# Attention on eight cores: the values' product once per four key tiles with 512 columns, in place of two steps with 256

## The chip, the cores and the metric

One Trainium2 chip, all eight cores, one launch. Every core runs the same program on its own 128 tokens, with the tokens rotated so that its own stand first. The metric is the device time in microseconds of the slowest core.

## What is computed

A transformer block with modulated layer norms on 1024 tokens of width 256. The part that matters here is the attention, with 16 heads of width 16 on 4 groups of keys and values:

```python
qkv = x @ Wqkv + bqkv
q, k, v = jnp.split(qkv, [D, D + KV], axis=-1)
...
scores = jnp.einsum('bqhd,bkhd->bhqk', q, k) / HD
prob = jax.nn.softmax(scores, axis=-1)
out = jnp.einsum('bhqk,bkhd->bqhd', prob, v).reshape(b, s, D)
return out @ Wout + bout
```

Ahead of it stand a layer norm, a scale and a shift; behind it the gated residual, a second norm and eight dense experts (gate and up, down), weighted by a router that keeps two of them per token.

## The kernel before, in words

**Tiling.** A core has 128 queries and all 1024 keys, in 8 tiles of 128 keys. A unit is one group g of 4 heads, so there are 4 units. A score step (`unit_scores`, L956) multiplies one key tile with the 4 heads x 128 queries of a unit: 128 keys by 512 columns in one PSUM bank, of which three take turns (3, 4, 5). Unit 0 is done in two parts of two heads each, with 256 columns. ScalarE reads the bank and writes the exponentials to `probs` (L475), four tiles (a quad) per buffer, three buffers.

**Values.** `values` (L959 to L975) multiplies a quad of exponentials with the values. Its four products use 32 columns of the array each: tile j of the quad goes to partitions 32j to 32j+31 of bank 6 (L971), so all four run side by side, and each of the four partition groups holds a sum over its own tiles. The operands are float32, and a float32 product is two records of TensorE in the trace, where a score, whose operands have the reduced type fp32r, is one. A unit has two quads (parts): the first opens the sum, the second closes it. Before the change a call does one half of the 512 columns (two of the four heads), so there are 16 calls with four products each. ScalarE copies bank 6 to SBUF once per unit (`attention_out`, L483). TensorE transposes that (`head_rows`, L981, the step "norm"), and VectorE sums the four partition groups (L677), takes the reciprocal of the denominators (L679) and multiplies (L681).

**Maxima.** Ahead of its exponentials each unit needs the row maxima of its heads: `head_scores` (L925) computes scores for one head in two halves with 512 columns, and VectorE reduces each (L668). When a unit's heads are done, VectorE joins the halves (L702) and splits the maximum into a high and a low part in the query operand (L706, L708). TensorE transposes that operand (`shift_rows`, L943, the step "shift") and ScalarE copies it out (L466). Only then can the unit's scores start.

**Order.** TensorE's order is written out by hand: for each unit, part and key tile, the table `BETWEEN` (L47 to L58) names what stands between two score steps, and the score step of the next tile is always issued ahead of what the table names. At the end of the table come the last quad's values, then the projection (L1000) and the last unit's norm. ScalarE and VectorE have orders of their own:

```python
            for n, (u, kt, part) in enumerate(order):
                if n + 1 < len(order):
                    unit_scores(*order[n + 1])
                for what, *which in BETWEEN[u, part][kt]:
                    steps[what](*which)
```

The steps "shift", "scale", "norm" and "attnT" share bank 7: each waits until the one before it in the table has been read (`misc_free`). The step "attnT" (L987) transposes two finished units' results, and VectorE copies them (L687).

**The experts' weights.** Beside the attention the gate and up weights are split into a high and a low part. 16 pieces of 128x512: ScalarE casts the high part of pieces 0 to 7 (L489), VectorE of pieces 8 to 15 (L692), in three batches: 8 and 9 after its last maxima; 10, 11 and 12 after norm 1; 13, 14 and 15 behind the copy L687 of "attnT" 0. GpSimd subtracts to get the low part (L368), in order, each piece behind its cast. In between it prepares the gates and the output weights (L376 to L393).

**Semaphores that the steps touch.** A score step n waits for the exponential n - 3. A quad's values wait for its exponentials and, for a unit's first quad, for the copy of the unit before. The exponentials of quad q wait for the values of quad q - 3. The copy of a unit waits for the values of both its quads.

Of the kernel before, what the change touches and what calls it, by code (L numbers as in the profile page):

```python
# [21 lines left out]
BLK = 512  # L22
H, G, HD = 16, 4, 16
# [14 lines left out]
VW = 32  # L38
QUADS = KT // 4
PROB_BUFS = 3  # L40
# [6 lines left out]
BETWEEN = {  # L47
    (0, 0): ((("scale",),), (("head", 4),), (("gate", 0, 1),), (("head", 5),), (("shift", 0, 1), ("gate", 1, 0)), (),
             (("head", 6),), (("gate", 1, 1),)),
    (0, 1): ((("head", 7),), (), (), (("head", 8),), (("values", 0, 0),), (("shift", 1, 1), ("head", 9)), (("values", 0, 1),),  # L50
             (("head", 10),)),
    (1, 1): ((), (), (("head", 11), ("values", 1, 0), ("values", 1, 1)), (("head", 12),),
             (("shift", 2, 1), ("head", 13), ("norm", 0)), (("values", 2, 0),), (("head", 14),), (("values", 2, 1),)),
    (2, 1): ((("head", 15),), (("values", 3, 0),), (("values", 3, 1),), (), (("shift", 3, 1),), (("values", 4, 0),), (("norm", 1),),
             (("values", 4, 1),)),
    (3, 1): ((), (("values", 5, 0),), (("values", 5, 1),), (("residual",),), (("norm", 2),), (), (("values", 6, 0), ("attnT", 0)),
             (("values", 6, 1),)),
}  # L58
LOW_ROW = 32
GU_BANKS = (3, 4, 5, 6, 1, 2)  # L60
# [18 lines left out]
def adaln_block(nc, first, x, wmod_a, wmod_b, wqkv, rows, wout, rwt, bgu, bdown, wgu, wdown, out):  # L79

    with ExitStack() as ctx:
        def sb(name, shape, dt=F32):
            return ctx.enter_context(nc.sbuf_tensor(name, shape, dt))
# [36 lines left out]
        def w_down(e):  # L120
# [33 lines left out]
        v_op = sb("v_op", [P, KT, G, VW])  # L154
        neg_half = sb("neg_half", [P, HALVES, H])
        neg_max = sb("neg_max", [P, H])
        probs = sb("probs", [P, PROB_BUFS, 4, BLK])
# [4 lines left out]
        attnT = sb("attnT", [P, C, P])  # L162
# [34 lines left out]
        ps = ctx.enter_context(nc.psum_tensor("ps", [P, 8, BLK], F32))  # L197
# [26 lines left out]
        score_full, exp_done, pv_done, attn_evac, norm_step, attn_ready = map(  # L224
            sem, ("score_full", "exp_done", "pv_done", "attn_evac", "norm_step", "attn_ready"))
# [23 lines left out]
        def score_step(u, kt, part):  # L249

            return KT * (u + (1 if u or part else 0)) + kt
# [572 lines left out]
        def _(pe):  # L824
            def columns(col, w, at):

                for c in range(C):
                    last = nc.tensor.matmul(col, w[:, c, at:at + P], silu_rep[:, c, 0:1], start=(c == 0), stop=(c == C - 1))  # L828
                return last
# [10 lines left out]
            for i in range(2 * C):  # L840
                last = columns(ps[:, 7, i:i + 1], w_mod_a, i * P)
            last.then_inc(mod_a_full, 1)

            def mod_b_column(bank, i):

                pe.wait_ge(mod_b_in, 16)
                return columns(ps[:, bank, i % C:i % C + 1], w_mod_b, D + i * P)
# [43 lines left out]
            for c in range(C):  # L891
                last = nc.tensor.matmul(ps[:, 6, 0:D], hT[:, c, 0:P], w_qkv[:, c, 0:D], start=(c == 0), stop=(c == C - 1))
# [14 lines left out]
            for c in range(C):  # L907
                last = mod_b_column(2, c)
# [47 lines left out]
                nc.tensor.matmul(ps[:, MAX_BANKS + n % SCORE_BANKS, cols], k_op[:, u // 2, kt * P:(kt + 1) * P],  # L956
                                 q_exp[:, u, heads, :].rearrange("p i t -> p (i t)"), start=True, stop=True).then_inc(score_full, 1)

            def values(quad, half):  # L959

                u, part = divmod(quad, QUADS)
                cols = slice(half * BLK // 2, (half + 1) * BLK // 2)
                pe.wait_ge(exp_done, score_step(u, 4 * (part + 1), 1))
                if part == 0 and u:
                    pe.wait_ge(attn_evac, u)
                if quad == 0:

                    pe.wait_ge(v_ones, 2)
                    pe.wait_ge(gates_evac, 1)
                for j in range(4):  # L970
                    last = nc.tensor.matmul(ps[j * VW:(j + 1) * VW, 6, cols], v_op[:, 4 * part + j, u, :],  # L971
                                            probs[:, quad % PROB_BUFS, j, cols], start=(part == 0 and half == 0),
                                            stop=(part == QUADS - 1 and half == 1))
                if half:
                    last.then_inc(pv_done, 1)  # L975

            def head_rows(u):
                misc_free_before(("norm", u))
# [29 lines left out]
            def gate_chunk(b, c):  # L1008
# [24 lines left out]
            head_scores(3)  # L1033
            gate_chunk(0, 0)
            steps = {"head": head_scores, "values": values, "shift": shift_rows, "norm": head_rows, "attnT": attention_rows,
                     "gate": gate_chunk, "scale": mod_b_scales, "residual": residual}
            order = [(u, kt, part) for u, part in BETWEEN for kt in range(KT)]
            unit_scores(*order[0])
            for n, (u, kt, part) in enumerate(order):
                if n + 1 < len(order):  # L1040
                    unit_scores(*order[n + 1])
                for what, *which in BETWEEN[u, part][kt]:
                    steps[what](*which)
            values(QUADS * G - 1, 0)
            values(QUADS * G - 1, 1)
            pe.wait_ge(max_done, HALVES * H)
            project_out(0)
            head_rows(G - 1)
# [23 lines left out]
            for c in range(C):  # L1072
                last = nc.tensor.transpose(ps[:, (7, 2)[c], 0:P], x1n[:, c * P:(c + 1) * P], ident)
# [6 lines left out]
            for c in range(C):  # L1080
                last = nc.tensor.matmul(ps[:, 7, 2 * P:2 * P + EXPERTS], h2T[:, c, :], rw_t[:, c, :], start=(c == 0),
                                        stop=(c == C - 1))
# [111 lines left out]
```

## Time and profile before

| what | value |
|---|---|
| device time, median of 3 runs | 101.06 us (100.65 to 101.24) |
| the profiled execution's own time | 101.68 us |
| span of its slowest core (core 1), the one profiled | 99.9 us |
| spans of all cores | 97.5 to 99.9 us |
| mean granted TensorE clock of core 1 | 0.945 |
| TensorE busy | 83.8 us (84%), 525 instructions |
| VectorE busy | 65.6 us (66%) |
| ScalarE busy | 48.7 us (49%) |
| GpSimd busy | 42.7 us (43%) |

The profiled execution's own time holds its slowest core's span and what lies around it. Busy is the union of the times in which an engine had an instruction running, over the whole span; the stages differ, and the attention runs from about 35 to 66 us of the span. Times in the rows further down count from the span's start. A TensorE record's length holds the way through the array, so the distance between two starts says more than a length.

### The profile page before, as it was taken

What the parts mean: (1) busy time and instruction counts of PE and PEld (TensorE: products, weight loads), DVE (VectorE), ACT (ScalarE), POOL (GpSimd) and SP (SyncE); (2) the same over time, 40 slices, a digit from 0 to 9 for tenths busy, and PEclk for the clock granted to TensorE, in tenths of its full rate; (3) what the DMA queues carried; (4) which work ended last, traced back from release to release, by engine and by line L of the source; (5) the groups of instructions that cost most, each with busy time, mean ns of one, the idle gap of its engine ahead of it and who ended that gap; (6) DMA issues with size and microseconds to landing.
All of it is one profiled execution on the core that took longest, in us unless ns stands there. A gap on an engine that the chain in (4) does not pass through costs nothing.

```text
span 99.9 us, 1615 instructions; the slowest of 8 cores (97.5 to 99.9 us)
## 1 busy us (share of the span) xinstructions
PE 83.8 (84%) x525; PEld 63.8 (64%) x525; DVE 65.6 (66%) x165; ACT 48.7 (49%) x108; POOL 42.7 (43%) x46
## 2 busy tenths in 40 slices
PE   0750499999996959999799999995899999999970
PEld 0740499897985948465554544544798878688850
DVE  0240755779989899979999729397448496445321
ACT  5000222535565958989467898930132562338210
POOL 7320320799000573999999587969020000000000
PEclk9999555589999999999999999999999999999998
DMA  2789989947688400399000000000000000000001
GB/s 59 103 78 286 362 157 301 394 184 249 210 358 253 203 0 0 85 374 381 10 0 0 0 7 0 0 3 0 0 0 7 0 0 0 0 0 3 0 0 53
DMA packets 2648, 10.28 MB, mean 103 GB/s; under 512 B 440, under 2 KB 704, under 8 KB 1744
## 3 DMA queue, kind: packets, MB, share of 16 engines
q1 hardware_dynamic: 2640, 10.18, 32.8%
q8 instruction: 4, 0.07, 0.3%
q14 instruction: 4, 0.03, 0.1%
HBM read 10.05 MB, written 0.13 MB: 102 GB/s over the span
## 4 chain that ended last, share of the span: by engine, by line
PE 63%; DVE 16%; DMA 9%; ACT 6%; issue 2%; SPq 1%; DVEq 0%
DMA w_mod_a<-in_wmod_a 9%; PE ps L971 8%; PE ps L956 7%; DVE neg_half L668 7%; PE ps L1119 7%; PE ps L868 5%; PE ps L828 4%; PE ps L1101 4%; PE ps L1097 4%; PE ps L1096 4%; PE ps L925 3%; PE ps L834 2%; PE ps L981 2%; PE ps L943 2%; DVE qx L706 2%
## 5 line engine op out<-in xcount | busy, mean ns | idle before, releaser
L668 DVE TENSOR_REDUCE neg_half<-ps 128x1 f32<-128x512 f32 x32 | 20.4, 683 | 1.5 <-PE ps L925 1.2
L475 ACT ACTIVATE probs<-ps 128x512 f32<-128x512 f32 (+1 forms) x40 | 19.2, 521 | 3.4 <-PE ps L956 3.0
L956 PE MATMUL ps<-queries,keys 128*128 128x512 f32 (+1 forms) x40 | 15.3, 417 | 0.2 <-ACT probs L475 0.2
L925 PE MATMUL ps<-keys,queries 128*128 128x512 f32 x32 | 11.7, 424 | 1.1 <-DVE neg_half L668 1.1
L368 POOL TENSOR_TENSOR queries<-early,gu_high 128x512 fp32r<-128x512 f32 x8 | 10.8, 1374 | 3.3 <-DVE gu_high L692 3.3
L956 PEld LDWEIGHTS ps<-queries,keys 128*128 128x128 f32 x40 | 7.3, 188 | 6.0 <-issue 2.5
L834 PE MATMUL ps<-first_sb 128*128 128x128 f32 x48 | 8.4, 333 | 3.0 <-DMA first_sb<-in_first 3.0
L325 POOL TENSOR_TENSOR rstd<-var_eps,minus_half 128x2 f32<-128x2 f32 (+1 forms) x5 | 3.7, 735 | 15.1 <-DVE var_eps L571 15.1
L834 PEld LDWEIGHTS ps<-first_sb 128*128 128x128 f32 x48 | 7.8, 244 | 3.1 <-DMA first_sb<-in_first 3.0
L368 POOL TENSOR_TENSOR gu_low_own<-gu_first,gu_high 128x512 fp32r<-128x512 f32 x4 | 5.1, 1279 | 10.8 <-ACT gu_high L489 10.8
L971 PE MATMUL ps<-probs,v_op 128*32 128x256 f32 x128 | 9.6, 389 | 0.0
L828 PE MATMUL ps<-silu_rep,w_mod_a 128*128 128x1 f32 x16 | 3.5, 352 | 4.9 <-DMA w_mod_a<-in_wmod_a 4.9
L411 ACT ACTIVATE early<-x_sb,minus_mean,rstd 128x256 f32<-128x256 f32 x4 | 2.4, 600 | 9.7 <-DVE minus_mean L588 9.7
L925 PEld LDWEIGHTS ps<-keys,queries 128*128 128x128 f32 x32 | 5.8, 188 | 2.1 <-issue 1.6
L794 DVE SCALAR_TENSOR_TENSOR probs<-probs,ps 128x256 f32<-128x256 f32 x8 | 3.3, 418 | 5.3 <-ACT probs L532 5.3
L828 PEld LDWEIGHTS ps<-silu_rep,w_mod_a 128*128 128x128 f32 x16 | 3.5, 330 | 5.2 <-issue 5.2
L539 ACT COPY probs<-ps 128x256 f32<-128x256 f32 x8 | 3.0, 373 | 7.8 <-PE ps L1110 7.6
L1096 PE MATMUL ps<-gu_high,keys 128*128 128x512 f32 x16 | 6.4, 397 | 0.0
L564 DVE BATCH_NORM_STATS2 stats<-x_sb 128x6 f32<-128x256 f32 x8 | 3.0, 416 | 4.9 <-DMA x_sb<-in_x 4.9
L868 PE MATMUL ps<-w_qkv,early 128*128 128x128 f32 x32 | 5.4, 338 | 0.4 <-DVE early L595 0.2
L868 PEld LDWEIGHTS ps<-w_qkv,early 128*128 128x128 f32 x32 | 5.0, 249 | 1.1 <-ACT early L418 0.6
L971 PEld LDWEIGHTS ps<-probs,v_op 128*32 128x32 f32 x128 | 2.8, 108 | 4.0 <-ACT probs L475 2.1
(140 smaller groups left out, 177.6 us busy)
## 6 DMA issues: line engine op xcount, KB each, us to landing
early<-in_wgu SPq DMA_DIRECT2D x3, 1024.0 KB, 5.6
x_sb<-in_x SPq DMA_DIRECT2D x4, 256.0 KB, 8.8
w_mod_b<-in_wmod_b SPq DMA_DIRECT2D x1, 1024.0 KB, 10.8
gu_first<-in_wgu SPq DMA_DIRECT2D x1, 1024.0 KB, 13.0
w_mod_b<-in_wdown SPq DMA_DIRECT2D x1, 1024.0 KB, 6.2
gu_first<-in_wdown SPq DMA_DIRECT2D x1, 1024.0 KB, 7.2
w_mod_a<-in_wmod_a SPq DMA_DIRECT2D x1, 512.0 KB, 9.1
w_qkv<-in_wqkv SPq DMA_DIRECT2D x1, 384.0 KB, 8.2
```

The source lines that it names most:

```text
L368: nc.gpsimd.tensor_tensor(gu_low[e][:, c, :], w_gu[e // 2][:, e % 2, c, :], gu_high[:, e, c, :].bitcast(F32), ALU.subtract).then_inc(gu_lo, 1)
L475: nc.scalar.activation(probs[:, quad % PROB_BUFS, kt % 4, cols], ps[:, MAX_BANKS + n % SCORE_BANKS, cols], ACT.Exp, scale=1.0 / HD).then_i ...
L668: nc.vector.tensor_reduce(neg_half[:, half, n:n + 1], ps[:, at % MAX_BANKS, :], AXIS_X, ALU.max, negate=True).then_inc(max_done, 1)
L828: last = nc.tensor.matmul(col, w[:, c, at:at + P], silu_rep[:, c, 0:1], start=(c == 0), stop=(c == C - 1))
L834: nc.tensor.matmul(ps[:, bank, 0:P], ident, ident, start=True, stop=True)
L868: last = nc.tensor.matmul(ps[:, 4 + half, at:at + 2 * KV], hT[:, c, t * P:(t + 1) * P], w_qkv[:, c, D:QKV], start=(c == 0), stop=(c == C - 1))
L925: nc.tensor.matmul(ps[:, at % MAX_BANKS, :], q_max[:, g, i, :], k_op[:, g // 2, half * BLK:(half + 1) * BLK], start=True, stop=True).then_ ...
L956: nc.tensor.matmul(ps[:, MAX_BANKS + n % SCORE_BANKS, cols], k_op[:, u // 2, kt * P:(kt + 1) * P], q_exp[:, u, heads, :].rearrange("p i t ...
L971: last = nc.tensor.matmul(ps[j * VW:(j + 1) * VW, 6, cols], v_op[:, 4 * part + j, u, :], probs[:, quad % PROB_BUFS, j, cols], start=(part ...
L1096: nc.tensor.matmul(ps[:, bank, :], h2_high[:, c, :], gu_high[:, e, c, :], start=False, stop=False)
L1097: nc.tensor.matmul(ps[:, bank, :], h2_high[:, c, :], gu_low[e][:, c, :], start=False, stop=False)
L1119: last = nc.tensor.matmul(ps[:, 0, 0:D], actT[:, e % 2, c, :], w_down(e)[:, c, :], start=False, stop=(e == EXPERTS - 1 and c == IC - 1))
```

## The change

The two calls of a quad become one, with all 512 columns per product. The calls in the table move as follows: quad 0 from tiles 4 and 6 of unit 0's second part to tile 6; quad 1 stays at tile 2 of unit 1, where both halves stood; quad 2 from tiles 5 and 7 to tile 6, behind head 14; quad 3 from tiles 1 and 2 of unit 2 to tile 2; quad 4 from tiles 5 and 7 to tile 6, behind norm 1; quad 5 from tiles 1 and 2 of unit 3 to tile 2; quad 6 from tiles 6 and 7 to tile 6, behind attnT 0, where its first half stood ahead of it; quad 7 stays behind the table. In all 8 calls with four products each stand in place of 16.

```diff
-    (0, 1): ((("head", 7),), (), (), (("head", 8),), (("values", 0, 0),), (("shift", 1, 1), ("head", 9)), (("values", 0, 1),),
-             (("head", 10),)),
-    (1, 1): ((), (), (("head", 11), ("values", 1, 0), ("values", 1, 1)), (("head", 12),),
-             (("shift", 2, 1), ("head", 13), ("norm", 0)), (("values", 2, 0),), (("head", 14),), (("values", 2, 1),)),
-    (2, 1): ((("head", 15),), (("values", 3, 0),), (("values", 3, 1),), (), (("shift", 3, 1),), (("values", 4, 0),), (("norm", 1),),
-             (("values", 4, 1),)),
-    (3, 1): ((), (("values", 5, 0),), (("values", 5, 1),), (("residual",),), (("norm", 2),), (), (("values", 6, 0), ("attnT", 0)),
-             (("values", 6, 1),)),
+    (0, 1): ((("head", 7),), (), (), (("head", 8),), (), (("shift", 1, 1), ("head", 9)), (("values", 0),), (("head", 10),)),
+    (1, 1): ((), (), (("head", 11), ("values", 1)), (("head", 12),), (("shift", 2, 1), ("head", 13), ("norm", 0)), (),
+             (("head", 14), ("values", 2)), ()),
+    (2, 1): ((("head", 15),), (), (("values", 3),), (), (("shift", 3, 1),), (), (("norm", 1), ("values", 4)), ()),
+    (3, 1): ((), (), (("values", 5),), (("residual",),), (("norm", 2),), (), (("attnT", 0), ("values", 6)), ()),
...
-            def values(quad, half):
+            def values(quad):
 
                 u, part = divmod(quad, QUADS)
-                cols = slice(half * BLK // 2, (half + 1) * BLK // 2)
                 pe.wait_ge(exp_done, score_step(u, 4 * (part + 1), 1))
...
                 for j in range(4):
-                    last = nc.tensor.matmul(ps[j * VW:(j + 1) * VW, 6, cols], v_op[:, 4 * part + j, u, :],
-                                            probs[:, quad % PROB_BUFS, j, cols], start=(part == 0 and half == 0),
-                                            stop=(part == QUADS - 1 and half == 1))
-                if half:
-                    last.then_inc(pv_done, 1)
+                    last = nc.tensor.matmul(ps[j * VW:(j + 1) * VW, 6, :], v_op[:, 4 * part + j, u, :],
+                                            probs[:, quad % PROB_BUFS, j, :], start=(part == 0), stop=(part == QUADS - 1))
+                last.then_inc(pv_done, 1)
...
-            values(QUADS * G - 1, 0)
-            values(QUADS * G - 1, 1)
+            values(QUADS * G - 1)
```

## Rows read from the trace of the kernel before

**Rows 1.** The first line of the profile's page: the span and those of the others.
```profile
span 99.9 us, 1615 instructions; the slowest of 8 cores (97.5 to 99.9 us)
```

**Rows 2.** Window: length, then busy us of PE, PEld, DVE, ACT, POOL, clock, DMA.
```profile
50.60:66.40 15.80, 15.80 (x137) 7.99 (x137) 11.37 (x27) 12.09 (x22) 12.46 (x11) 1.00 0.00 1
```

**Rows 3.** Timeline of VectorE: start, length, instructions [idle before it, what ended it].
```profile
34.05 0.74 DVE L702 TENSOR_TENSOR neg_max<-neg_half 128x2 f32<-128x2 f32 x1
...
43.48 1.29 DVE L668 TENSOR_REDUCE neg_half<-ps 128x1 f32<-128x512 f32 x2 [0.31 <-PE ps L925]
...
47.58 0.16 DVE L702 TENSOR_TENSOR neg_max<-neg_half 128x4 f32<-128x4 f32 x1
...
56.17 0.17 DVE L708 TENSOR_TENSOR qx<-neg_max,qx 128x4 fp32r<-128x4 f32 x1
...
63.80 0.44 DVE L677 TENSOR_REDUCE summed<-ps 128x68 f32<-128x272 f32 x1 [1.52 <-PE ps L981]
...
65.09 0.29 DVE L687 COPY attnT<-ps 128x128 f32<-128x128 f32 x1 [0.30 <-PE ps L987]
...
68.64 1.28 DVE L681 TENSOR_TENSOR attn<-summed,rden 128x64 f32<-128x64 f32 x1
```

**Rows 4.** Line L681: count, shortest/median/longest ns, first and last start.
```profile
L681 DVE TENSOR_TENSOR attn<-summed,rden x4: 224/677/1285, 52.1 to 68.6; 128x64 f32<-128x64 f32 x4
```

**Rows 5.** Timeline of GpSimd.
```profile
33.48 2.52 POOL L368 TENSOR_TENSOR gu_low_own<-gu_first,gu_high 128x512 fp32r<-128x512 f32 x2 [8.35 <-ACT gu_high L489]
...
46.33 1.29 POOL L384 TENSOR_TENSOR gates<-w_mod_a 128x512 f32<-128x512 f32 x1
47.69 1.42 POOL L389 TENSOR_TENSOR w_out<-w_out,gates 128x256 f32<-128x256 f32 x2
...
65.80 1.41 POOL L368 TENSOR_TENSOR queries<-early,gu_high 128x512 fp32r<-128x512 f32 x1 [1.09 <-DVE gu_high L692]
67.18 2.67 POOL L368 TENSOR_TENSOR keys<-early,gu_high 128x512 fp32r<-128x512 f32 x2
```

**Rows 6.** Timeline of TensorE, units 1 to 3.
```profile
46.38 1.07 PE L971 MATMUL ps<-probs,v_op 128*32 128x256 f32 x16
...
52.31 0.63 PE L925 MATMUL ps<-keys,queries 128*128 128x512 f32 x2
52.78 0.40 PE L956 MATMUL ps<-queries,keys 128*128 128x512 f32 x1
53.11 0.64 PE L971 MATMUL ps<-probs,v_op 128*32 128x256 f32 x8
53.68 0.50 PE L956 MATMUL ps<-queries,keys 128*128 128x512 f32 x1
54.01 0.63 PE L925 MATMUL ps<-keys,queries 128*128 128x512 f32 x2
...
55.37 0.50 PE L956 MATMUL ps<-queries,keys 128*128 128x512 f32 x1
55.80 0.64 PE L971 MATMUL ps<-probs,v_op 128*32 128x256 f32 x8
...
56.93 0.60 PE L943 MATMUL ps<-first_sb,qx 128*128 128x128 f32 x4
...
58.60 0.60 PE L981 MATMUL ps<-first_sb,attn_raw 128*128 128x128 f32 x4
...
63.16 0.60 PE L981 MATMUL ps<-first_sb,attn_raw 128*128 128x128 f32 x4
...
64.73 0.33 PE L987 MATMUL ps<-first_sb,attn 128*128 128x128 f32 x1
```

**Rows 7.** Timeline of ScalarE.
```profile
55.90 0.60 ACT L475 ACTIVATE probs<-ps 128x512 f32<-128x512 f32 x1 [0.40 <-PE ps L956]
56.50 0.59 ACT L483 COPY attn_raw<-ps 128x512 f32<-128x512 f32 x1
...
66.56 0.59 ACT L483 COPY attn_raw<-ps 128x512 f32<-128x512 f32 x1 [1.44 <-PE ps L971]
```

## The prediction

> **What bounds the kernel now.** I read the page's head first: the profiled core spans 99.9 us and the others 97.5 or more [rows 1], so all eight run one program at nearly one pace and one core can be argued on. Then a window over the attention from unit 1's last tiles to unit 3's last values: TensorE is busy for all of its 15.80 us, at a granted clock of 1.00 (the 2.4 GHz level); ScalarE has 12.09, VectorE 11.37, GpSimd 12.46 us of work in it [rows 2]. So TensorE carries this stretch, and time taken out of it should come off, unless something stands close behind.
>
> Something does. The chain of waits runs from the last values through the copy out of PSUM, four transposes and a multiplication on VectorE (L681) at 68.64 [rows 3]. That multiplication is listed with 1.28 us, though it has only 128x64 elements: its four instances in the trace take from 0.22 us up [rows 4]. Beside it, GpSimd's last two subtractions run from 67.18 for 2.67 us, to 69.85 [rows 5], and L681 ends at 69.92 [rows 3], 0.07 behind. I read that as VectorE waiting for GpSimd's operation. Undisturbed L681 would end near 68.86, so the TensorE side has 1.06 us in hand, and what sets the tail is GpSimd's last three subtractions, which start at 65.80 after an idle 1.09 us, waiting for VectorE's cast [rows 5]. VectorE issues that cast behind the copy L687 at 65.09 [rows 3], and L687 waits for TensorE's transpose L987 at 64.73 [rows 6]. **So the number to forecast is how much earlier L987 runs**, not how much work TensorE saves.
>
> The Trainium skill says the same of these two engines (SBUF — State Buffer, "Who interferes with whom"): a VectorE instruction with two SBUF inputs contends with a GpSimd instruction that reads SBUF. By that rule, the trace agrees: 68.64 to 69.92 against 69.85.
>
> **The step's price.** A split half alone: the score before it is followed by the values after 0.33 (52.78 to 53.11), the next score comes 0.57 later (53.68), and the one behind that after 0.33 (54.01); without values between, 512-column products follow each other by 0.23 to 0.24 (two in 0.47, from 52.31 to 52.78) [rows 6]. So a half costs 0.33 + 0.57 + 0.33 - 0.23 - 0.23 = 0.77, and two cost 1.54. The one place where two halves stand together takes 1.07 where a half alone takes 0.64 [rows 6]: 256 more columns on each of the four column groups cost 0.43, and the rest is going into and out of the 32-column form. One step with 512 should cost 0.77 + 0.43 = 1.20, and a separate quad saves 0.34. No float32 product with 512 columns is in the trace. The bounds for the second half are 0.24 (a 512-column product of the other kind) and 0.57 (a half with its way out); I take 0.43, since that is the same data in the same form. Saving per quad: 0.34, with ends 0.20 and 0.53. Quads 1 and 7 stood together already: nothing. Quads 0, 2, 3, 4, 5 and 6 save 0.34 each, 2.0 us in all; what follows is how little of it arrives. No DMA is moved, and none is issued between these steps. The number of products halves, 64 to 32; their queueing is hidden behind the columns streamed.
>
> **Up to 50.6 us: nothing.** Quad 0 waits in one piece until tile 6, so a score, the shift transposes and a head's scores go ahead of it, and VectorE's idle 0.31 at 43.48 [rows 3] closes; its maxima then end 0 to 0.31 earlier, by my replay 0.17. But the joined minimum at 47.58 (L702) would then start at about 47.41, inside GpSimd's operation that ends at 47.62 [rows 3, 5]. The row at 34.05 shows the same instruction stretched to 0.74, where GpSimd has two operations in 2.52 us from 33.48, the first done near 34.74 [rows 3, 5]. So L702 ends with GpSimd's operation too, and the cast and the subtraction behind it then meet L389's pair, 47.69 to 49.11 [rows 5], as they do now. The shift of unit 2 stays put. GpSimd's own work there does not move.
>
> **Unit 1's end and unit 2.** Quad 2 goes in one piece behind head 14: its first half no longer stands ahead, so 52.31 becomes 51.54 (0.77 less), values at 52.11, the first score of unit 2 at 53.11, which is 0.33 *later* than now; the next score 53.44 (now 53.68), head 15 at 53.67 (now 54.01). Then scores 54.13 and 54.36, quad 3 at 54.69, next score 55.69 against 56.37 now (0.57 behind the half at 55.80): 0.68 saved, two quads' worth. ScalarE's copy of unit 1's sums comes 0.70 after the second half starts now (55.80 to 56.50 [rows 6, 7]), so 1.13 after the whole one: 55.82. But the shift of unit 3 needs VectorE's L708, whose row at 56.17 ends at 56.34 [rows 3] and depends on maxima that I do not move: transposes at 56.49 where TensorE could be there at 56.25. **0.44 is left** of 0.68 (56.93 now).
>
> **Norm 1 and quad 4.** The transposes take 0.60, ScalarE's copy of the shift 0.59 (as the copy at 56.50 [rows 6, 7]), with 0.12 of handing over: norm 1, for which the shift's bank must be free, goes at 57.80 (58.60 now [rows 6], behind half of quad 4, which the change puts after it): 0.80 ahead, TensorE idle some 0.3. Then quad 4 at 58.23, unit 3's first score at 59.23, held back by the long step as unit 2's was.
>
> **Quad 5.** The fourth score of unit 3 needs the bank of the first, whose exponential starts 0.53 behind its score and takes 0.60 (55.37 to 55.90, its row 0.60 long [rows 6, 7]): 59.23 + 0.53 + 0.60 = 60.36, so the score goes at 60.42 and not at 60.02. That takes 0.40 back. Quad 5 at 60.75, the next score 61.74: 0.41 ahead. Norm 2 follows at 62.75 against 63.16 [rows 6]. VectorE's sum L677 starts 0.64 behind it now (63.80) and takes 0.44 [rows 3]: done at 63.83. L987 needs it, since it writes the same bank, and stands *ahead* of quad 6 in the new order, where now half of quad 6 precedes it. TensorE could issue it at 63.75; it goes at 63.97, **0.76 earlier** than 64.73 [rows 6].
>
> **The tail.** L687 0.37 behind it, cast, and GpSimd's three at 65.04 instead of 65.80, the last done near 69.09. They are otherwise free: GpSimd's earlier three move ahead with norm 1. Quad 6 and quad 7 then run as one stay, the copy at 66.56 [rows 7] comes at 66.22, so L681 would start at 68.30 and is held until 69.16. Everything behind it, TensorE's experts too, moves by the same 0.76.
>
> **Sum.** Profiled execution: 101.68 us for a span of 99.9, so 1.8 lie around the span and do not change; 101.68 - 0.76 = 100.92. It was 0.62 above the median of the runs, 101.06; the saving is the same: **100.3 us**.
>
> **Rivals.**
> *More than that: about 99.9.* If the cast behind L702 gets ahead of GpSimd's L389, in the gap between 47.62 and 47.69 [rows 5], the shift of unit 2 comes up to 0.49 earlier and the DVE bound at 56.34 with it; or the bank wait at quad 5 is short. Either gives 1.1 to 1.25 in place of 0.76. For it: the gap exists and the two starts are within 0.1 us. Against: VectorE ended with GpSimd's operation, not before the next, at 34.05 [rows 3]. The rule that favours it is in the SBUF page of the Trainium skill ("Who interferes with whom"): who issues first keeps the port pair for the whole instruction; the row at 34.05 shows only that VectorE waits, not who wins a gap.
> *Nearly nothing: 100.7.* The TensorE side, not GpSimd, decides at L681 and only the 0.34 of the last copy arrives, or a 512-column half costs 0.57: then 0.14 more at each of the three quads ahead of norm 2's path, 0.76 - 0.42 = 0.34. For it: no row with that shape. Against: 1.06 us in hand on that side, and 1.07 against 0.64.
> *Slower: 101.7.* ScalarE becomes the bound. The long step holds back the first scores of units 2 and 3 by 0.33 each; if ScalarE has no slack, both reach the end: +0.66. It decides if a unit of eight tiles takes ScalarE longer than TensorE. For it: I found 0.4 lost to just this wait at quad 5. Against: ScalarE has 12.09 us of work in TensorE's 15.80 [rows 2], and the change takes some 1 us from the stretch: 12.09 against about 14.8.
> *The change does not do what it says.* If the product were built as two of 256 columns, they would still stand in one stay, and the time is the forecast's.
>
> **The numbers.** Forecast 0.53, more 0.17, nearly nothing 0.20, slower 0.10. A measurement of this kernel tells about 0.5% (0.5 us) from no change. The first two lie beyond it: faster 0.70; the third within: 0.20; slower 0.10. The range goes from 99.7 (1.25 saved and the scatter of the runs, 100.65 to 101.24 before) to 101.1, which takes in the third case and leaves out the slower one.
>
> **What would show it.** Right: values in 8 stays of about 1.07 us (the last 16 records with quad 6's in one row of about 1.9); the first scores of units 2 and 3 later against their neighbours; shift 3 with a short idle of TensorE behind VectorE's L708; norm 1 behind a wait for ScalarE; L681 still at over 0.8 us and ending with GpSimd's last subtraction, which starts its three at about 65.0. Wrong: L681 at 0.3 us, stays longer than 1.2 us, the shift of unit 2 earlier than before, or ScalarE without idle time from 53 to 64 us.

## The result, and the profile after

The changed kernel takes 100.10 us (median of 8 runs, 99.89 us the lowest) against 101.09 us for the kernel before, runs taken side by side. The ratio is 0.9912, 95% interval 0.9888 to 0.9936, so 0.65 to 1.13 us less. One of the eight runs (106.04 us) had four cores at a lower granted clock, 0.85 to 0.95, and is left out of the ratio. The forecast was 100.3, in the range 99.7 to 101.1, and faster; the gain is there, but under 1%.

Its profiled execution took 100.24 us; the profiled core (core 0) spans 98.4 us. The cores differ by when they begin (the first shift, unit 0's, starts at 30.1 to 31.3 us of their spans after the change), so spans say little. What happens between is the same on all eight cores to within 0.07 us, and from here on times are counted from an instruction: **T2** is the start of the transposes of unit 2's shift, 49.28 in the trace of before, 48.59 after.

The timeline of TensorE after, in the stretch of [rows 6]:

```profile
48.59 0.63 PE L940 MATMUL ps<-first_sb,qx 128*128 128x128 f32 x4 [0.66 <-DVE qx L705]
...
50.31 0.71 PE L953 MATMUL ps<-queries,keys 128*128 128x512 f32 x2
50.86 0.62 PE L922 MATMUL ps<-keys,queries 128*128 128x512 f32 x2
51.41 1.06 PE L967 MATMUL ps<-probs,v_op 128*32 128x512 f32 x8
52.40 0.73 PE L953 MATMUL ps<-queries,keys 128*128 128x512 f32 x2
...
55.68 0.60 PE L940 MATMUL ps<-first_sb,qx 128*128 128x128 f32 x4
...
56.96 0.66 PE L975 MATMUL ps<-first_sb,attn_raw 128*128 128x128 f32 x4
57.55 1.06 PE L967 MATMUL ps<-probs,v_op 128*32 128x512 f32 x8
58.54 0.96 PE L953 MATMUL ps<-queries,keys 128*128 128x512 f32 x3
59.73 0.51 PE L953 MATMUL ps<-queries,keys 128*128 128x512 f32 x1 [0.23 <-ACT probs L472]
...
62.16 0.60 PE L975 MATMUL ps<-first_sb,attn_raw 128*128 128x128 f32 x4
...
63.29 0.33 PE L981 MATMUL ps<-first_sb,attn 128*128 128x128 f32 x1
63.55 1.92 PE L967 MATMUL ps<-probs,v_op 128*32 128x512 f32 x16
```

Every stay in the 32-column form is 1.06 or 1.07 long with 8 records, as two halves together were before, and the next score starts 0.99 to 1.00 behind it. From unit 0's first shift to the end of the last multiplication TensorE is busy for 34.44 us before and 33.94 after in the two profiled cores, at a granted clock of 1.00 in both; the sums over the whole span (83.8 and 82.1) come from cores whose mean clocks differ (0.945 and 1.000), and say little. The row at 59.73 is the wait for a bank behind unit 3's first exponential: 0.23 us of idle ahead of it.

VectorE at the end of the attention, and GpSimd's last piece, which a narrow window of its timeline shows alone:

```profile
62.80 0.44 DVE L674 TENSOR_REDUCE summed<-ps 128x68 f32<-128x272 f32 x1 [2.00 <-PE ps L975]
...
63.66 0.29 DVE L684 COPY attnT<-ps 128x128 f32<-128x128 f32 x1
63.87 2.19 DVE L689 CAST gu_high<-early 128x512 fp32r<-128x512 f32 x3
66.94 0.44 DVE L674 TENSOR_REDUCE summed<-ps 128x68 f32<-128x272 f32 x1 [0.88 <-PE ps L975]
67.41 0.18 DVE L676 RECIPROCAL rden<-summed 128x4 f32<-128x4 f32 x1
67.63 0.86 DVE L678 TENSOR_TENSOR attn<-summed,rden 128x64 f32<-128x64 f32 x1
```
```profile
67.14 1.26 POOL L365 TENSOR_TENSOR keys<-early,gu_high 128x512 fp32r<-128x512 f32 x1
```

The multiplication is still stretched, 0.86 in place of 1.28 [rows 3], and ends at 68.49, 0.09 behind GpSimd's piece (68.40).

Against the forecast, all from T2 (before and after are starts in the two traces; for the forecast 49.28 is taken off its times):

| event | before | forecast | after |
|---|---|---|---|
| unit 3's shift (TensorE) | 7.65 | 7.21 | 7.09 |
| norm 1 | 9.32 | 8.52 | 8.37 |
| unit 3's first score | 9.67 | 9.95 | 9.95 |
| unit 3's fourth score | 11.88 | 11.14 | 11.14 |
| norm 2 | 13.88 | 13.47 | 13.57 |
| attnT 0 | 15.45 | 14.69 | 14.70 |
| ScalarE's last copy of the sums | 17.27 | 16.94 | 16.95 |
| last multiplication, start | 19.36 | 19.02 | 19.04 |
| last multiplication, end | 20.64 | 19.88 | 19.89 |

The multiplication's end is 0.75 us earlier; from unit 0's first shift to T2 it is 17.30 us before and after; and from the multiplication's end to the end of the span it is 29.9 to 30.0 in both. So the trace accounts for 0.75 us, all of it between T2 and that end; the measured 0.65 to 1.13 holds it.

### The profile page after: what moved, and what is told of

It reads as the page before. It is cut to its first block, busy times and chain, and to the rows that moved or that the text cites. A ratio compares the mean times of both kernels' runs of the same rounds, so it can differ in the third digit from the quotient of the medians.

```text
span 98.4 us, 1483 instructions; the slowest of 8 cores (97.2 to 98.4 us)
## 1 busy us (share of the span) xinstructions
PE 82.1 (83%) x461; PEld 61.0 (62%) x461; DVE 65.1 (66%) x165; ACT 48.1 (49%) x108; POOL 42.8 (43%) x46
## 4 chain that ended last, share of the span: by engine, by line
PE 53%; DVE 23%; DMA 9%; ACT 8%; issue 3%; SPq 1%; POOL 1%; DVEq 0%
DMA w_mod_a<-in_wmod_a 9%; DVE neg_half L665 8%; PE ps L1112 7%; PE ps L967 7%; PE ps L953 5%; PE ps L1094 4%; PE ps L1089 4%; PE ps L1090 4%; PE ps L825 4%; PE ps L922 3%; ACT probs L472 3%; PE ps L855 3%; PE ps L975 2%; PE ps L831 2%; DVE qx L703 2%
## 5 line engine op out<-in xcount | busy, mean ns | idle before, releaser
L472 ACT ACTIVATE probs<-ps 128x512 f32<-128x512 f32 (+1 forms) x40 | 18.8, 524 | 3.4 <-PE ps L953 3.3
L953 PE MATMUL ps<-queries,keys 128*128 128x512 f32 (+1 forms) x40 | 14.1, 411 | 0.4 <-ACT probs L472 0.4
L967 PE MATMUL ps<-probs,v_op 128*32 128x512 f32 x64 | 8.3, 603 | 0.0
L1089 PE MATMUL ps<-gu_high,keys 128*128 128x512 f32 x16 | 6.4, 397 | 0.0
L689 DVE CAST gu_high<-early 128x512 fp32r<-128x512 f32 x8 | 5.2, 695 | 0.0
L1094 PE MATMUL ps<-gu_high,keys 128*128 128x512 f32 x16 | 5.0, 393 | 0.0
L674 DVE TENSOR_REDUCE summed<-ps 128x68 f32<-128x272 f32 x4 | 1.7, 436 | 4.4 <-PE ps L975 4.4
```

Of the source, the lines that this page charges most:

```text
L472: nc.scalar.activation(probs[:, quad % PROB_BUFS, kt % 4, cols], ps[:, MAX_BANKS + n % SCORE_BANKS, cols], ACT.Exp, scale=1.0 / HD).then_i ...
L689: nc.vector.tensor_copy(gu_high[:, e, c, :], w_gu[e // 2][:, e % 2, c, :]).then_inc(gu_hi_dve, 1)
L967: last = nc.tensor.matmul(ps[j * VW:(j + 1) * VW, 6, :], v_op[:, 4 * part + j, u, :], probs[:, quad % PROB_BUFS, j, :], start=(part == 0), ...
L1089: nc.tensor.matmul(ps[:, bank, :], h2_high[:, c, :], gu_high[:, e, c, :], start=False, stop=False)
L1094: last = nc.tensor.matmul(ps[:, bank, :], h2_low[:, c, :], gu_high[:, e, c, :], start=False, stop=(c == C - 1))
```

## The experiments

Each run was timed in five rounds beside the kernel before. The ratio's interval is some 0.2 to 0.5% either way, so the distances in the traces are the finer scale: from unit 0's shift they agree on all cores of a run to 0.07 us, but for one core of g2. They were these (us; the end of the last multiplication from T2, and from unit 0's first shift, which also holds what happens ahead of T2):

| run | ratio to before, 95% | T2 from unit 0's shift | end from T2 | end from unit 0's shift |
|---|---|---|---|---|
| before | 1 | 17.30 | 20.64 | 37.93 |
| after | 0.9912 (0.9888 to 0.9936) | 17.30 | 19.89 | 37.20 |
| e1 | 0.9873 (0.9843 to 0.9902) | 17.30 | 19.52 | 36.81 |
| e2 | 0.9946 (0.9926 to 0.9967) | 17.30 | 20.23 | 37.54 |
| e3 | 0.9921 (0.9893 to 0.9949) | 17.30 | 19.90 | 37.20 |
| e4 | 0.9926 (0.9902 to 0.9950) | 17.30 | 19.91 | 37.22 |
| f1 | 0.9861 (0.9818 to 0.9904) | 17.30 | 19.57 | 36.87 |
| f2 | 0.9845 (0.9798 to 0.9892) | 17.30 | 19.25 | 36.55 |
| f3 | 0.9939 (0.9906 to 0.9971) | 16.38 | 21.24 | 37.61 |
| f4 | 0.9794 (0.9740 to 0.9848) | 16.38 | 19.50 | 35.89 |
| g1 | 0.9806 (0.9766 to 0.9846) | 17.30 | 18.95 | 36.26 |
| g2 | 0.9805 (0.9777 to 0.9833) | 16.36 to 16.50 | 19.53 to 19.63 (one core 19.29) | 36.0 (one core 35.67) |
| g3 | 0.9795 (0.9771 to 0.9820) | 16.42 | 19.62 | 36.03 |

### The transpose behind quad 6 (e1)

```diff
-... (("norm", 2),), (), (("attnT", 0), ("values", 6)), ()),
+... (("norm", 2),), (), (("values", 6), ("attnT", 0)), ()),
```

> The changed kernel with one swap in the table: quad 6 stands ahead of the transpose of units 0 and 1's results (attnT 0), not behind it. Theory (GpSimd's last three subtractions set the tail, and they start from that transpose): the transpose moves from 14.70 us behind unit 2's shift to about 15.5, GpSimd's piece 13 with it, the multiplication of the last norm ends 0.8 us later; time about 100.9, ratio to the kernel before 0.998. Rival (only TensorE's amount of work counts): one more stay in the 32-column form, 0.34 us or less, so about 100.4, ratio 0.994 or lower, with the last norm's multiplication not held up.

This run brought my theory down. The transpose moved as foreseen (15.54 from T2, 0.84 later), and GpSimd's three pieces with it (piece 13 at 16.61, the last done at 20.66 in place of 19.81). But the multiplication ended at 19.52, *earlier* than in the changed kernel, and 1.1 us before GpSimd was done. VectorE, and GpSimd's pieces 14 and 15, each from a narrow window:

```profile
67.67 0.18 DVE L676 RECIPROCAL rden<-summed 128x4 f32<-128x4 f32 x1
67.88 0.51 DVE L678 TENSOR_TENSOR attn<-summed,rden 128x64 f32<-128x64 f32 x1
```
```profile
66.86 1.45 POOL L365 TENSOR_TENSOR keys<-early,gu_high 128x512 fp32r<-128x512 f32 x1
...
68.27 1.26 POOL L365 TENSOR_TENSOR keys<-early,gu_high 128x512 fp32r<-128x512 f32 x1
```

The multiplication starts at 67.88 inside piece 14, which ends at 68.31, and is done at 68.39. It waits for **the operation that GpSimd has running** and is done 0.08 behind that one's end, though piece 15 stands right behind it (its row starts at 68.27). In the kernel before, piece 15 had started 0.05 us ahead of the multiplication's 68.64 [rows 3], nearly the worst moment:

```profile
68.59 1.25 POOL L368 TENSOR_TENSOR keys<-early,gu_high 128x512 fp32r<-128x512 f32 x1
```

GpSimd's queue as a whole does not hold the multiplication.

### The transpose ahead of quad 6, halves as before (e2)

```diff
-... (("values", 6, 0), ("attnT", 0)),
+... (("attnT", 0), ("values", 6, 0)),
```

> The kernel before with one swap: attnT 0 stands ahead of the first half of quad 6. Nothing else. Theory: the transpose can go once VectorE has summed norm 2 (64.24 in the profile of before), so about 0.35 us earlier than 64.73; piece 13 and the end follow: ratio 0.9965 (100.7 us). Rival (TensorE's work counts): nothing is taken out, ratio 1.000.

Measured: the transpose 0.44 earlier (15.00), the multiplication's end 0.41 earlier, its length 0.88 in place of 1.28, ratio 0.9946. It starts at 19.34 as before: only the moment at which piece 15 begins moved, by 0.4. One swap of two steps, no work taken out, gives over half of what the whole change gives.

### Halves in one stay (e3)

```diff
-                for j in range(4):
-                    last = nc.tensor.matmul(ps[j * VW:(j + 1) * VW, 6, :], ...
+                for half in range(2):
+                    cols = slice(half * BLK // 2, (half + 1) * BLK // 2)
+                    for j in range(4):
+                        last = nc.tensor.matmul(ps[j * VW:(j + 1) * VW, 6, cols], ...
```

> The changed kernel, but every call makes its products as two sets of four with 256 columns, back to back, 64 products in all as before. Theory (the price of a separate half is the way into and out of the 32-column form, not the number of products): the call takes 1.00 us to the next score, as with 512 columns, and the time is the changed kernel's within 0.1 us, ratio 0.991. Rival (the wider product is what is cheap): the call takes 1.1 us or more, and the ratio lies at 0.994 or above.

As expected: TensorE's row of a quad is the same length with twice the records, and the end of the multiplication is that of the changed kernel to 0.01 us.

```profile
51.88 1.07 PE L969 MATMUL ps<-probs,v_op 128*32 128x256 f32 x16
52.88 0.73 PE L953 MATMUL ps<-queries,keys 128*128 128x512 f32 x2
```

The wider product brings nothing; what a step saves on TensorE, it saves by one entry into the 32-column form and one exit in place of two.

### Piece 13 cast early, values as before (e4)

```diff
-HIGH_AT_DVE = ((8, 9), (10, 11, 12), (13, 14, 15))
+HIGH_AT_DVE = ((8, 9), (10, 11, 12, 13), (14, 15))
```

> The kernel before with piece 13's cast moved from the third batch of VectorE's casts to the end of the second, so that GpSimd need not wait for the transpose. Values as before, in halves. Theory (the multiplication of the last norm waits for GpSimd's last subtraction): GpSimd goes on from piece 12 (64.71) without a wait, is done near 68.8, the multiplication takes some 0.25 us and ends near 68.9 in place of 69.93: 1.0 us, ratio 0.990, as much as the whole change. Rival (TensorE alone sets the tail, or the long multiplication has another cause): ratio 1.000, the multiplication still 1.28 us.

Half right: the end moved by 0.73, not 1.0. GpSimd ran four pieces without a wait, but then idled for 0.36 behind cast 14. That cast took 1.15 us beside piece 13, to 0.29 behind its end, where a cast of this size takes 0.42 with GpSimd idle. And the last piece still covered the multiplication's start:

```profile
59.90 5.60 POOL L368 TENSOR_TENSOR queries<-early,gu_high 128x512 fp32r<-128x512 f32 x4 [1.11 <-DVE gu_high L692]
65.87 2.61 POOL L368 TENSOR_TENSOR keys<-early,gu_high 128x512 fp32r<-128x512 f32 x2 [0.36 <-DVE gu_high L692]
```

VectorE's multiplication stands at 67.98 there with 0.58, and ends at 68.56 against GpSimd's 68.48.

### The last piece held, without and with the change (f1, f2)

```diff
                 e, c = divmod(i, C)
...
+                if i == EXPERTS * C - 1:
+                    pool.wait_ge(attn_ready, G)
                 g = i - GU_LOW_FIRST * C
```

> The kernel before with one wait more on GpSimd: its last subtraction (piece 15) waits until the last norm's multiplication is done. Theory as the first runs left it (a VectorE operation with two inputs in SBUF waits for the operation that GpSimd has running when it starts, and takes the gap behind it): the multiplication starts 19.35 us behind unit 2's shift as before, piece 14 is just over by then, so it ends near 19.6 in place of 20.64; ratio 0.9895. Rival (the multiplication is long by itself, or must wait for all of GpSimd's queue): it ends at 20.6 or later, ratio 1.000 or above.

> The changed kernel with the same hold of piece 15. Theory: the multiplication starts at 19.04 and ends near 19.26 in place of 19.89; 1.38 us less than the kernel before, ratio 0.986. The distance to the run with this hold on the kernel before is then 0.32 us: what the change is worth on TensorE's side of the tail. Rival (the change acts through GpSimd's pieces alone): no distance between the two.

Both came out as the new theory has it. In f1 the multiplication takes what it takes alone, and GpSimd's last piece follows it:

```profile
67.80 0.22 DVE L683 TENSOR_TENSOR attn<-summed,rden 128x64 f32<-128x64 f32 x1
```
```profile
66.32 1.47 POOL L370 TENSOR_TENSOR keys<-early,gu_high 128x512 fp32r<-128x512 f32 x1
68.16 1.27 POOL L370 TENSOR_TENSOR keys<-early,gu_high 128x512 fp32r<-128x512 f32 x1 [0.37 <-DVE attn L683]
```

It ends at 19.57 from T2, 1.07 earlier than before, for one wait on GpSimd. In f2 it ends at 19.25. So with the last piece out of the way **the change is worth 0.32 us** in the trace, in place of 0.75; the other 0.43 of its gain came from where piece 15 happened to begin. In the times the two runs can't be told apart (99.97 and 99.76 us, intervals overlapping); the 0.32 rests on the traces, where all eight cores have it.

The table of the result shows where it comes from. Unit 3's shift is 0.56 earlier; a net 0.25 of that is gone by norm 2, with the waits for ScalarE in between (g1 below gets part of it back); and behind norm 2 nothing is added (3.39 us from there to the last copy before, 3.38 after), since attnT 0, which now stands ahead of quad 6, waits for VectorE's sum (63.24) before it starts at 63.29. How much of the 0.32 belongs to the merged stays, and how much to the new places of the calls in the table, no run separates.

### GpSimd held at unit 2's shift (f3)

```diff
             pool.wait_ge(wout_in, 16)
+            pool.wait_ge(shift_lo, 4)
             for c in range(C):
```

> The changed kernel with GpSimd held between the gates and the weighting of w_out until the maxima of unit 2 are split. Theory (the cast and the subtraction ahead of unit 2's shift each wait out one of GpSimd's operations): unit 2's shift comes 16.5 us behind unit 0's first, not 17.3. But GpSimd's later pieces slide by 0.5 us, the join of unit 3's maxima falls into piece 7, and unit 3's shift comes at 24.4 to 24.8 behind unit 0's first, where it is at 24.4 without the hold: the 0.8 us are lost again, ratio 0.991 to 0.995. Rival (these operations are long by themselves): unit 2's shift stays at 17.3.

The first part of the expectation: T2 comes 16.4 behind unit 0's shift in place of 17.3. The cast and the subtraction that split the maxima take 0.17 each in place of 0.72 and 0.65. The second part too: unit 3's shift comes at 24.8, 0.4 later than without the hold, and the run is 0.4 us slower than the changed kernel in the trace. VectorE in f3, and GpSimd's piece 7:

```profile
46.82 0.17 DVE L704 CAST qx<-neg_max 128x4 fp32r<-128x4 f32 x1
47.03 0.17 DVE L706 TENSOR_TENSOR qx<-neg_max,qx 128x4 fp32r<-128x4 f32 x1
...
54.03 1.28 DVE L700 TENSOR_TENSOR neg_max<-neg_half 128x4 f32<-128x4 f32 x1
```
```profile
54.00 1.30 POOL L365 TENSOR_TENSOR queries<-early,gu_high 128x512 fp32r<-128x512 f32 x1
```

Four numbers per partition are joined in 0.16 when GpSimd is idle; here it took 1.28, since it came 0.03 us behind the start of a subtraction.

### Three holds, with and without the change (f4, g3), and quad 4 ahead of norm 1 (g1, g2)

```diff
+            pool.wait_ge(shift_lo, 4)
...
+                if i == 7:
+                    pool.wait_ge(shift_lo, 5)
+                if i == EXPERTS * C - 1:
+                    pool.wait_ge(attn_ready, G)
```

> The changed kernel with three holds of GpSimd: as in the run before this one, piece 7 until unit 3's maxima are split, and piece 15 until the last multiplication. Theory: the 0.8 us at unit 2's shift now stay (unit 3's shift near 23.6 behind unit 0's first), and the tail's multiplication is not held by piece 15; about 2.0 us less than the kernel before, ratio 0.980. It may be 0.98 to 0.985, since pieces 8 to 14 slide and can meet other operations of VectorE. Rival (TensorE's work alone sets the middle): unit 3's shift stays at 24.4, ratio 0.986.

> The kernel before, values in halves, with the three holds of GpSimd. It says what the change itself is worth once GpSimd's phase is out of the way. Theory: unit 2's shift at 16.4 behind unit 0's first, the last multiplication ends 19.6 behind it, so 36.0, where the changed kernel with the same holds has 35.90 (ratio 0.979 to 0.981): nearly nothing left of the change. Rival (the change is worth its 0.75 us whatever GpSimd does): 0.75 us behind the changed kernel with holds, 36.6, ratio 0.987.

f4 takes 99.15 us against 101.25 for the kernel before beside it, ratio 0.9794, and 2.04 us less in the trace. It has the lowest ratio of the study, but the times do not tell it from g1, g2 and g3. Unit 3's shift comes at 23.7. g3 has the same holds with the values still in halves, ratio 0.9795; in the trace it is 0.14 us behind f4, and 1.90 ahead of the kernel before. So **with GpSimd kept out of the way, next to nothing of the change is left**: the other 0.2 us of f1's and f2's distance went because unit 3's shift comes 7.25 to 7.35 behind T2 in f4, not 7.09, where the halves have 7.68. By the trace, head 15's scores are late there: VectorE's maxima start late, since norm 0's multiplication is stretched to 1.26 by another subtraction. That cause I did not test.

The other place where TensorE's saving is lost is the wait for ScalarE ahead of norm 1. In g1 and g2 quad 4 stands there.

```diff
-    (2, 1): (..., (("norm", 1), ("values", 4)), ()),
+    (2, 1): (..., (("values", 4), ("norm", 1)), ()),
```

> The changed kernel with piece 15 held and quad 4 ahead of norm 1 in the table, where norm 1 waits for ScalarE's copy of unit 3's shift. Theory (two waits for ScalarE, that one and the bank wait at unit 3's fourth score, eat 0.8 us of what the merged steps free on TensorE): the quad fills the wait, unit 3's first score comes 0.5 us earlier, norm 2 at 13.1 behind unit 2's shift in place of 13.56, the last multiplication ends at 18.8 in place of 19.25: 1.8 us less than the kernel before, ratio 0.982. Rival (VectorE or GpSimd bind that stretch): norm 2 stays at 13.5, ratio 0.986.

> The changed kernel with the three holds of GpSimd and quad 4 ahead of norm 1. If both theories hold and their savings add up: 2.4 us less than the kernel before, ratio 0.976. If the later norm 1 pushes VectorE's second batch of casts into GpSimd's pieces: nothing more than the three holds alone, 0.980.

g1 (last piece held) has norm 2 at 13.20 in place of 13.56 and ends at 18.95, 0.30 ahead of f2: the direction and most of the size. The wait for the bank at unit 3's fourth score stays (0.22 idle at 59.87), since it moves with the first score:

```profile
57.30 1.06 PE L969 MATMUL ps<-probs,v_op 128*32 128x512 f32 x8
58.29 0.66 PE L977 MATMUL ps<-first_sb,attn_raw 128*128 128x128 f32 x4
58.71 0.94 PE L955 MATMUL ps<-queries,keys 128*128 128x512 f32 x3
59.87 0.49 PE L955 MATMUL ps<-queries,keys 128*128 128x512 f32 x1 [0.22 <-ACT probs L474]
```

In g2 the savings did not add up: the ratio is 0.9805, and seven of its cores end the multiplication 36.0 behind unit 0's shift, 0.1 later than in f4, the eighth at 35.67. That is the outcome of the expectation's second branch, and the traces show the same collision at two places. On the seven cores norm 2's multiplication meets piece 12 and takes 1.3 us (0.84 in f4), so the casts behind it and pieces 13 and 14 come 0.1 later from T2 than in f4; on the eighth it takes 0.22, and they come 0.3 earlier than on the seven. The last multiplication then starts at 18.9 to 19.0 from T2 (18.8 on the eighth), ahead of f4's 19.26, but well inside piece 14, which is not held, and takes 0.6 (0.52).

## Why the prediction was right, and where not

**The step's price: right.** 0.34 us per separate quad was forecast from entering, leaving and 0.43 for 256 more columns; the stays are 1.06 to 1.07, the next score 0.99 to 1.00 behind, where the forecast had 1.00. e3 shows that it is the number of stays.

**Up to T2, nothing: right,** and for the reason given. T2 stays at 17.30, with 0.66 of VectorE's idle time in one piece where it had 0.31 and 0.30. Its maxima ended 0.04 earlier, not 0.17, but the cast and the subtraction behind the join meet GpSimd's operations just the same (0.72 and 0.65, before 0.68 and 0.64); f3 shows that without them the shift comes 0.9 earlier.

**Unit 3's shift: off by 0.12.** The step "depends on maxima that I do not move" was wrong: head 15's scores come earlier, and VectorE's maxima, one of which before started 0.16 late, now run through. VectorE was done 0.17 earlier, and the shift came 0.56 earlier, not 0.44, without the forecast wait of TensorE, which itself got there 0.12 later than the forecast's 56.25.

**Norm 1, quad 4 and quad 5: right to 0.15 us.** The wait behind unit 3's first exponential is there, and the fourth score comes at 11.14 as forecast. Norm 1 was 0.15 early, lost again since the values follow the transposes later than I had them; norm 2 came 0.31 earlier, not 0.41.

**attnT 0: right** (0.75 for 0.76) in that it waits for VectorE's sum. The last hundredth is luck: norm 2 came 0.10 later than forecast, and the transpose started 0.05 behind the sum, not 0.14.

**The tail: the number right, the reason wrong.** The step "what sets the tail is GpSimd's last three subtractions" failed. e1 had them 0.84 later and the multiplication 0.37 earlier. What holds the multiplication is the one operation that runs when it starts. In the two kernels compared, that was the last piece, so moving it by 0.75 moved the end by 0.75, and the forecast came out; in f1 the same end comes 1.07 earlier while the last piece is done 0.4 later. What I called "the TensorE side has 1.06 us in hand" was time lost to one collision. That the number held is luck in this: all the signs named for "right" came but TensorE's idle at shift 3, the stretched multiplication and the pieces' start at 15.77 from T2 (15.76 forecast) among them, and none of them could tell three pieces from the last one; only moving the pieces in e1 could. The Trainium skill (SBUF — State Buffer, "Who interferes with whom") states that who issues first has the port pair for the whole of that instruction. By that rule, the trace agrees: 68.31 to 68.39 in e1, 68.40 to 68.49 after.

**The rivals.** "Slower" by ScalarE: the first scores of units 2 and 3 did come later, by about 0.3, without reaching the end. "Nearly nothing", with 0.34, is what the change is worth when the last piece is held (0.32): the last copy's 0.32, as that rival had it. "More" did not occur: the cast began at 47.05, and GpSimd's next operation had begun at 47.00.

## What to carry to other kernels

Where two engines wait for each other operation by operation, ask at what moment a short operation on the path meets a long one beside it: a change of 0.4 us anywhere ahead moves it in or out, and the gain or loss says little about the change. Here three waits that keep GpSimd off three short stretches of VectorE gave 1.9 us in the trace without the merged step, and 2.0 with it; the wait on the last piece alone gave 1.07. Test a small edit also with that collision taken away, before crediting it. And count entries into a narrow form of the array, not products: two halves in one stay cost what one wide product does.

## What the runs showed of the hardware

A VectorE multiplication of 128x64 elements took 0.22 us alone, and 0.51, 0.86 and 1.28 us with a GpSimd subtraction of 128x512 beside it, each time ending 0.07 to 0.09 us behind the GpSimd operation that ran at its start. GpSimd operations back to back do not keep VectorE out: in e1 the multiplication started inside the first of two and was done 1.14 us ahead of the second's end. A join of 128x4 elements took 1.28 us in f3 in place of 0.16. It is not only operations with two inputs: the cast of 128x4 took 0.72 us after the change in place of 0.17 in f3, and a cast of 128x512 1.15 us in e4 in place of 0.42. And float32 products of 512 columns on four groups of 32 columns take as long as two sets of 256: 1.06 to 1.07 us for either, at a granted clock of 1.00 in the stretch, after the change and in e3.
